# Attention scores with six of the nine bf16 products, alternate heads on opposite halves of the partitions, and other PSUM bank and instruction sizes

**Profile.** The page is one execution under the profiler, slowest core; times in us unless marked ns, Lnnn a source line. Parts: engine busy times, 40 slices in busy tenths (PEclk is TensorE's granted clock), DMA queues, the critical chain, the costliest instruction groups (busy, mean ns, idle before and its releaser), DMA issues.

```text
span 1430.1 us, 28127 instructions
## 1 busy us (share of the span) xinstructions
PE 1383.3 (97%) x8192; PEld 665.9 (47%) x8192; DVE 1179.5 (82%) x2890; ACT 780.1 (55%) x1028; POOL 159.9 (11%) x459
## 2 busy tenths in 40 slices
PE   4999999999699999999999999999999999999998
PEld 2666666666233332333323332332322467767776
DVE  7878877777988888888888888888888587777775
ACT  3433333333177777777777777777777633323332
POOL 3011111111211111111111111111111000000000
PEclk9999999999799999999999999999999999999999
DMA  6000000000101111111111111111112210111000
GB/s 192 1 23 12 13 23 23 23 23 23 56 32 49 48 50 56 50 48 47 47 47 47 48 50 52 53 49 47 47 47 66 57 34 25 33 33 32 24 8 16
DMA packets 47014, 59.18 MB, mean 41 GB/s; under 512 B 8928, under 2 KB 25184, under 8 KB 46944
## 3 DMA queue, kind: packets, MB, share of 16 engines
q1 hardware_dynamic: 46944, 58.35, 12.9%
HBM read 32.51 MB, written 25.43 MB: 41 GB/s over the span
## 4 chain that ended last, share of the span: by engine, by line
PE 89%; DVE 6%; issue 2%; DMA 1%; SPq 0%; ACT 0%; DVEq 0%; ACTq 0%
PE ps L763 20%; PE ps L903 17%; PE ps L866 17%; PE ps L887 15%; PE ps L750 14%; PE ps L720 2%; DVE mx L1234 1%; DVE X L1088 1%; PE ps L740 1%; PE ps L684 1%; PE ps L876 1%; DVE act L1076 1%; PE ps L727 0%; PE ps L757 0%; DMA o_parts<-ot 0%
## 5 line engine op out<-in xcount | busy, mean ns | idle before, releaser
L1234 DVE TENSOR_REDUCE mx<-ps 128x1 f32<-128x512 f32 x1024 | 640.2, 684 | 83.5 <-PE ps L866 78.1
L657 ACT ACTIVATE probs<-ps 128x1024 f32<-128x1024 f32 x512 | 501.6, 1019 | 189.8 <-PE ps L887 189.6
L866 PE MATMUL ps<-K,Q 96*128 96x512 bf16 x1008 | 389.0, 387 | 4.0 <-DVE mx L1234 4.0
L887 PE MATMUL ps<-Q,K 99*128 99x512 bf16 x1024 | 387.3, 381 | 0.3 <-ACT probs L657 0.3
L588 ACT ACTIVATE sg<-ps,unscale 128x512 f32<-128x512 f32 x256 | 173.8, 687 | 309.7 <-PE ps L763 282.1
L903 PE MATMUL ps<-probs,vh 128*32 128x512 f32 x2048 | 272.6, 604 | 0.6 <-ACT probs L657 0.6
L750 PEld LDWEIGHTS ps<-w,act 128*128 128x128 f32 x2048 | 247.9, 192 | 17.1
L866 PEld LDWEIGHTS ps<-K,Q 96*128 96x128 bf16 x1008 | 98.0, 97 | 332.3 <-DVE mx L1234 273.5
L750 PE MATMUL ps<-w,act 128*128 128x128 f32 x2048 | 249.0, 275 | 0.0
L1076 DVE SCALAR_TENSOR_TENSOR act<-ps,unscale,sg 128x512 f32<-128x512 f32 x256 | 183.3, 745 | 58.1 <-PE ps L763 17.9
L763 PE MATMUL ps<-x_hi,w_hi 128*128 128x512 f16 x512 | 194.9, 381 | 11.8 <-DVE act L1076 7.7
(11 more groups left out here) (88 smaller groups left out, 623.0 us busy)
## 6 DMA issues: line engine op xcount, KB each, us to landing
o_parts<-ot SPq DMA_DIRECT2D x64, 256.0 KB, 3.7
Q<-q_stack SPq DMA_DIRECT2D x64, 144.0 KB
K<-k_stack SPq DMA_DIRECT2D x192, 48.0 KB
att<-o_parts SPq DMA_DIRECT2D x16, 256.0 KB, 3.6
q_stack<-parts SPq DMA_DIRECT2D x24, 128.0 KB, 2.3
k_stack<-parts SPq DMA_DIRECT2D x24, 128.0 KB, 2.3
probs<-w_in SPq DMA_DIRECT2D x8, 256.0 KB, 4.7
rden<-rdens SPq DMA_DIRECT2D x8, 256.0 KB, 4.0
```

The costliest lines, as they stand in the source:

```text
L657: nc.scalar.activation(probs[:, kb % PSLOTS, :], score[kb % 2].rearrange("p a b -> p (a b)"), ACT.Exp, scale=SCALE).then_inc(probs_ready, 1)
L866: nc.tensor.matmul(maxps[bank], Q[0:FILLED, u, t * P:(t + 1) * P], K[0:FILLED, u, half * CH:(half + 1) * CH], start=True, stop=True).then_ ...
L887: last = nc.tensor.matmul(score[kb % 2][:, j, :], K[0:ROWS, u, kb * P:(kb + 1) * P], Q[0:ROWS, u, j * CH:(j + 1) * CH], start=True, stop=True)
L1234: nc.vector.tensor_reduce(mx[:, u % 2, i % 2, i // 2:i // 2 + 1], bank, AX_X, ALU.max).then_inc(max_read, 1)
```

**Old kernel.**

| | before |
|---|---|
| time, median of 3 runs | 1433.43 us (1431.8 to 1436.04) |
| the profiled execution's own time (span) | 1430.1 us |
| TensorE (PE) busy in the span | 1383.3 us, 97% |
| VectorE (DVE) busy | 1179.5 us, 82% |
| ScalarE (ACT) busy | 780.1 us, 55% |
| PE, 800 to 900 us | 100.00 of 100 us |
| DVE, 800 to 900 us | 88.33 of 100 us |
| ACT, 800 to 900 us | 73.78 of 100 us |
| granted TensorE clock, 800 to 900 us | 1.00 |
| chain that ended last | PE 89%, DVE 6%; L903 17%, L866 17%, L887 15% |
| DMA share of 16 engines, 800 to 900 us | 0.14 |

**Computes.**

```python
x = x + 0.5 * ffn(layernorm(x), Wr, W1, W2)          # 8 experts, top 2, F = 256
x = x + attn(layernorm(x), qkv_w, qkv_b, out_w, out_b)
x = x + 0.5 * ffn(layernorm(x), Wr, W1, W2)

# attn: B, T = 4, 1024; 16 heads of 8 dims
q, k = apply_rotary(q), apply_rotary(k)
scores = einsum('bhqd,bhkd->bhqk', q, k) * 8 ** -0.5
weights = softmax(scores, axis=-1)
attn = einsum('bhqk,bhkd->bhqd', weights, v) @ out_w + out_b
```

**Patch.** Of the nine products of parts the three smallest are dropped: six groups of 8 rows make 48 rows (51 with the maximum), written in this order by twice as many stores. A slot of Q and K now takes 64 partitions: heads 0 and 1 of each four lie on partitions 0 to 63, heads 2 and 3 on 64 to 127, so that head n's key scores and head n+2's max scores, neighbours in TensorE's program, read opposite halves. Max scores get two pairs of banks, and one reduction takes the maximum over 1024 scores (the second step, `whole_max`, goes away). Key scores get three single banks, shared with the transposed maxima, and each exponential takes 512 columns. The weighing moves behind the max score of its place in the loop, and the transposition ahead of the key score.

```diff
+K_PARTS = (0, 0, 0, 1, 1, 2)
+Q_PARTS = (0, 1, 2, 0, 1, 0)
+GROUPS = len(K_PARTS)
+STACK = GROUPS * HD
+ROWS = STACK + PARTS
+HALF = 64
...
-        Q = sb("Q", [P, QSLOTS, T], BF16)
-        K = sb("K", [P, QSLOTS, T], BF16)
+        Q_all = sb("Q", [P, QSLOTS // 2, T], BF16)
+        K_all = sb("K", [P, QSLOTS // 2, T], BF16)
+        Q = [Q_all[u // 2 * HALF:(u // 2 + 1) * HALF, u % 2, :] for u in range(QSLOTS)]
+        K = [K_all[u // 2 * HALF:(u // 2 + 1) * HALF, u % 2, :] for u in range(QSLOTS)]
...
-        score = [ps[:, 2 * s:2 * s + 2, :] for s in range(2)]
-        maxps = [ps[:, 4 + s, :] for s in range(3)]
+        score = [ps[:, SCORE_PLACE[i] % SCORE_BANKS, :] for i in range(HALVES)]
+        maxps = [ps[:, SCORE_BANKS + 2 * s:SCORE_BANKS + 2 * s + 2, :] for s in range(2)]
...
-                sp.dma_start(Q[0:STACK, u, :], q_part).then_inc(head_loaded[u], 16)
-                for j in range(PARTS):
-                    at = j * PARTS * HD
-                    sp.dma_start(K[at:at + PARTS * HD, u, :],
-                                 k_stack[bass.ds(n, 1), j, :, :].to_broadcast((PARTS, HD, T))).then_inc(head_loaded[u], 16)
+                for tile, stack in ((Q, q_stack), (K, k_stack)):
+                    sp.dma_start(tile[u][0:STACK, :],
+                                 stack[bass.ds(n, 1)].rearrange("n s t -> (n s) t")).then_inc(head_loaded[u], 16)
...
-                    nc.scalar.activation(probs[:, kb % PSLOTS, :], score[kb % 2].rearrange("p a b -> p (a b)"),
+                    nc.scalar.activation(probs[:, kb % PSLOTS, j * CH:(j + 1) * CH], score[i],
                                          ACT.Exp, scale=SCALE).then_inc(probs_ready, 1)
...
+                if half == 0:
+                    pe.wait_ge(max_read, KB * n + t - 1)
+                last = nc.tensor.matmul(maxps[t % 2][:, half, :], Q[u][0:STACK, t * P:(t + 1) * P],
+                                        K[u][0:STACK, half * CH:(half + 1) * CH], start=True, stop=True)
...
+                bank_free(n, SCORE_PLACE[i], row)
+                nc.tensor.matmul(score[i], K[u][0:ROWS, kb * P:(kb + 1) * P],
+                                 Q[u][0:ROWS, j * CH:(j + 1) * CH], start=True, stop=True).then_inc(scores_in_psum, 1)
...
-                nc.vector.tensor_reduce(mx[:, u % 2, i % 2, i // 2:i // 2 + 1], bank, AX_X, ALU.max).then_inc(max_read, 1)
+                nc.vector.tensor_reduce(mx[:, u % 2, t:t + 1], pair.rearrange("p a b -> p (a b)"), AX_X,
+                                        ALU.max).then_inc(max_read, 1)
```

More of the change, by code:

```diff
@@ L49 @@
 PARTS = 3
-STACK = PARTS * PARTS * HD
-FILLED = 96
-ROWS = FILLED + PARTS
+K_PARTS = (0, 0, 0, 1, 1, 2)
[4 more added lines that the diff above has]
+HALF = 64
 PAIRS = KB // 2
@@ L61 @@
 MT_AT = 7
-MAX_BANK = [(i + (i >= MT_AT) + (i == HALVES - 1)) % 3 for i in range(HALVES)]
-MT_BANK = MT_AT % 3
-FIRST_BANKS = 6
+SCORE_BANKS = 3
+PLACES = 18
+SCORE_PLACE = [i + (i >= MT_AT) for i in range(HALVES)]
+MT_BANK = MT_AT % SCORE_BANKS
+FIRST_PAIRS = 3
 W_OPS = 5
@@ L73, in at_least, with place_before @@
     eng.wait_ge(sem, count)
+def place_before(place, row):
+    if place >= SCORE_BANKS:
+        n, before = 0, place - SCORE_BANKS
+    else:
+        n, before = -1, place - SCORE_BANKS + PLACES
+    if before == PLACES - 1 or (before == MT_AT and not row):
+        before -= SCORE_BANKS
+    if before == MT_AT:
+        return n, None
+    return n, SCORE_PLACE.index(before)
 class Order:
@@ L109, in build @@
 def build(nc, x_in, qkv_w, qkv_b, v_b, out_w, out_b, wr_t, w1_in, w2_t, cos_t, sin_t, out):
-    q_stack = nc.dram_tensor("q_stack", (NH, PARTS, HD, T), BF16).ap()
-    k_stack = nc.dram_tensor("k_stack", (NH, PARTS, HD, T), BF16).ap()
+    q_stack = nc.dram_tensor("q_stack", (NH, STACK, T), BF16).ap()
+    k_stack = nc.dram_tensor("k_stack", (NH, STACK, T), BF16).ap()
     rdens = nc.dram_tensor("rdens", (NCH, H, CH), F32).ap()
@@ L182, in build @@
         vh = sb("vh", [P, 2, KB, VW])
-        mx = sb("mx", [P, 2, 2, KB])
+        mx = sb("mx", [P, 2, KB])
         negm = sb("negm", [P, 2, KB])
@@ L207, in build @@
         vpsum = ps[:, 7, :].rearrange("p (t h d) -> p t h d", t=TPC, h=H)
-        score = [ps[:, 2 * s:2 * s + 2, :] for s in range(2)]
-        maxps = [ps[:, 4 + s, :] for s in range(3)]
-        first_maxps = [ps[:, b, :] for b in range(FIRST_BANKS)]
-        mpsum = ps[0:PARTS * KB, 4 + MT_BANK, 0:P // 2].bitcast(BF16)
+        score = [ps[:, SCORE_PLACE[i] % SCORE_BANKS, :] for i in range(HALVES)]
+        maxps = [ps[:, SCORE_BANKS + 2 * s:SCORE_BANKS + 2 * s + 2, :] for s in range(2)]
+        first_maxps = [ps[:, 2 * s:2 * s + 2, :] for s in range(FIRST_PAIRS)]
+        mpsum = ps[0:PARTS * KB, MT_BANK, 0:P // 2].bitcast(BF16)
         opsum = ps[:, 7, :]
@@ L260, in build @@
         max_read = sem("max_read")
-        max_ready = sem("max_ready")
         mparts_ready = sem("mparts_ready")
@@ L311, in store_parts @@
             def store_parts(r, u):
-                for w, stack in ((0, q_stack), (1, k_stack)):
+                for w, stack, which in ((0, q_stack, Q_PARTS), (1, k_stack, K_PARTS)):
                     sp.wait_ge(lo_ready, 4 * r + 2 * u + w + 1)
-                    for i in range(PARTS):
-                        dst = stack[bass.ds(r * H, H), i, :, u * CH:(u + 1) * CH]
+                    for g, i in enumerate(which):
+                        dst = stack[bass.ds(r * H, H), g * HD:(g + 1) * HD, u * CH:(u + 1) * CH]
                         sp.dma_start(dst, parts[:, w, i, :]).then_inc(stored[w], 16)
@@ L325, in _ @@
             for w in range(2):
-                sp.wait_ge(stored[w], 16 * PARTS * (NCH - 1))
+                sp.wait_ge(stored[w], 16 * GROUPS * (NCH - 1))
             def load_head(r, u):
@@ L332, in load_head @@
                 at_least(sp, probs_used, PAIRS * (n - QSLOTS + 1))
-                q_part = q_stack[bass.ds(n, 1)].rearrange("n i d t -> n (i d) t").to_broadcast((PARTS, PARTS * HD, T))
-                sp.dma_start(Q[0:STACK, u, :], q_part).then_inc(head_loaded[u], 16)
-                for j in range(PARTS):
-                    at = j * PARTS * HD
-                    sp.dma_start(K[at:at + PARTS * HD, u, :],
-                                 k_stack[bass.ds(n, 1), j, :, :].to_broadcast((PARTS, HD, T))).then_inc(head_loaded[u], 16)
+                for tile, stack in ((Q, q_stack), (K, k_stack)):
+                    sp.dma_start(tile[u][0:STACK, :],
+                                 stack[bass.ds(n, 1)].rearrange("n s t -> (n s) t")).then_inc(head_loaded[u], 16)
             def load_mrow(r, u):
@@ L343, in load_mrow @@
                 sp.wait_ge(mrow_ready, n + 1)
-                sp.dma_start(Q[FILLED:ROWS, u, :].rearrange("p (t c) -> p t c", t=KB),
+                sp.dma_start(Q[u][STACK:ROWS, :].rearrange("p (t c) -> p t c", t=KB),
                              mrow[:, u % 2, :]).then_inc(mrow_loaded[u], 16)
@@ L361, in _ @@
             for w in range(2):
-                sp.wait_ge(stored[w], 16 * PARTS * NCH)
+                sp.wait_ge(stored[w], 16 * GROUPS * NCH)
             def head(r, u, load=True, rows=True):
@@ L454, in _ @@
             seq.then(nc.gpsimd.memset(vh[:], 1.0))
-            seq.then(nc.gpsimd.memset(Q[64:96, :, :], 0.0))
-            seq.then(nc.gpsimd.memset(K[64:96, :, :], 0.0))
-            nc.gpsimd.memset(K[96:P, :, :], 1.0).then_inc(stacks_ready, 1)
+            seq.then(nc.gpsimd.memset(K_all[32:HALF, :, :], 1.0))
+            nc.gpsimd.memset(K_all[HALF + 32:P, :, :], 1.0).then_inc(stacks_ready, 1)
             pool.wait_ge(stacks_ready, 1)
@@ L483, in max_parts @@
                 seq.start(PER * n + order0)
-                pool.wait_ge(max_ready, n + 1)
+                pool.wait_ge(max_read, KB * (n + 1))
                 at_least(pool, mT_in_psum, n - 1)
                 alone(pool)
-                seq.then(nc.gpsimd.tensor_scalar(negm[:, 0, :], mx[:, s, 0, :], -1.0, None, ALU.mult))
+                seq.then(nc.gpsimd.tensor_scalar(negm[:, 0, :], mx[:, s, :], -1.0, None, ALU.mult))
                 alone(pool)
@@ L567, in hi_part @@
                 sc.wait_ge(rot_sum, 2 * c + w + 1)
-                at_least(sc, stored[w], 16 * PARTS * c)
+                at_least(sc, stored[w], 16 * GROUPS * c)
                 nc.scalar.activation(parts[:, w, 0, :], qf[:, w, :], ACT.Copy).then_inc(hi_ready, 1)
@@ L650, in head @@
                 n = QSLOTS * r + u
[L651 to L656, removed]
-                    nc.scalar.activation(probs[:, kb % PSLOTS, :], score[kb % 2].rearrange("p a b -> p (a b)"),
+                for i in range(HALVES):
+                    kb, j = i // 2, i % 2
+                    if i == MT_AT and more:
+                        mrow_copy(r + (u + 1) // QSLOTS, (u + 1) % QSLOTS)
+                    sc.wait_ge(scores_in_psum, HALVES * n + i + 1)
+                    if i % 4 == 0:
+                        at_least(sc, probs_used, PAIRS * (n - 1) + i // 4 + 1)
```

(96 more changed lines are left out.)

**Predicted.** TensorE bound the head loop at 2.85 us a cycle; with overlap the others bind, at 2.5 us with waits. Saving 0.35 us in 256 cycles, about 88 us, less a few, gives 1350 us from 1433, range 1315 to 1400.

**After the run.** Faster: a run takes 4.3% less time than it did.

The changed kernel takes 1371.57 us (median of 4 runs, 1371.04 to 1372.73) against 1432.97 us before (median of 4, with one more run than the table above): ratio 0.9572, 95% interval 0.9558 to 0.9585, 61.4 us less. The profiled execution has a span of 1369.9 us beside 1430.1.

What follows compares the result with a forecast made beforehand.

Steps and rivals of the forecast that it cites:

- the overlap of the score matmuls: Head loop, TensorE: eight score matmuls, paired on separate halves, take 0.9 us, not 1.75; TensorE needs about 2.0 us a cycle.
- The ground that the prediction gave for the overlap: Head loop, weighing: its eight records take about 1.0 us together though each lasts about 0.6, hinting that separate parts work at once.
- VectorE (2.3 us): Head loop: two reductions of 1024 take about 2.3 us a cycle, where four reductions took 2.48.
- ScalarE (2.42 us): Head loop: exponentials of 512 take 2.2 us a cycle, a quarter of a head's copies adds 0.22, together 2.42.
- 2.5 us: Head loop: the new cycle, some waits included; saves 0.35 us in each of 256 cycles, about 88 us.
- a fixed cost: Head loop, VectorE: 0.08 us of the 0.62 us that each of the four old reductions takes.
- 0.55 us: Head loop, ScalarE: time put for a following exponential of 512; a single copy of 512 takes 0.60.
- spread these copies evenly over ScalarE's time: Head loop: copies `ot` and `mrow`, 0.87 us a head, counted as a quarter, 0.22 us, in each cycle.
- "a few" us: Doubled stores and edges of the loop: a few us lost to the stores and the shorter overlap, off the 88 saved.
- The strongest way to a slower kernel: Head loop: halves do not overlap, TensorE keeps 2.85 us, coarser hand-overs add 0.15 a cycle: 1472 us; slower, chance 0.09.
- The fall of the granted clock in TensorE's gaps: Head loop: a granted clock falling in TensorE's new gaps would also cost time; no size or separate chance given.

**Why the prediction was right, and where it missed.**

Three things stand in TensorE's program of the head loop: key scores (L887 before, L907 after, for ScalarE's exponentials), max scores (L866, L878 after, for VectorE's maxima) and the weighing of the values (L903, L921 after). A cycle is four key scores, four max scores and a weighing; a head has four cycles, and one of them also has the transposition of the maxima.

**The main cause is the overlap of the score matmuls.** The prediction said that a key score and a max score on opposite halves of the partitions run side by side, so that the eight of a cycle take 0.9 us and not 1.75. They do run in pairs: in the changed kernel the starts of a pair lie within 0.01 us of each other, where they were 0.22 us apart, and one pair starts about 0.22 us behind another unless it has to wait; the time fell from 1432.97 to 1371.57 us. The Trainium skill ("TensorEngine Tiling (Array Packing)", section Key Properties) says that different tiles of the array can load weights and multiply in parallel; the traces agree. Three runs separate this from the rest of the change. The kernel before with only the six products and the opposite halves takes 1375.12 us, against 1433.77 for the kernel before on the same chip; 52.4 of the 56.3 us that the loop gained are there already. The changed kernel with all heads on one half, with rows as few, has its score matmuls one behind the other again, 0.43 us apart at a granted clock of 0.50, so few rows alone do not pair them. The changed kernel with the nine products back on 96 and 99 rows, so without opposite halves, takes 1461.27 against 1434.34, at a granted clock of 1.00, with score matmuls 0.22 us apart and a cycle of 2.85 us. The new banks, the reduction over 1024, the exponentials of 512 columns and the new order thus cost 27 us alone, and beside the overlap they bring 3.6 us by the medians, with overlapping intervals of the two ratios (0.9573 to 0.9605, and 0.9558 to 0.9585). The ground that the prediction gave for the overlap was a hint only: its eight weighing matmuls that take 1.0 us together use four groups of columns on all 128 rows, not halves of the rows, and the 0.6 us of one stands on the page before and not in the row that it cited.

**The mechanism of the new limit was only half named.** The prediction expected VectorE (2.3 us) or ScalarE (2.42 us) to set the cycle, with some waiting, and took 2.5 us. The usual cycle is 2.47 us, but neither engine's rate sets it. It is a ring through three score banks: weighing 0.99 us, first key score 0.33, hand-over 0.10, its exponential 0.61, hand-over 0.05, fourth key score 0.39, next weighing. The fourth key score needs the bank that the first one, behind the weighing, has filled. With half of each of VectorE's reductions left out the time stays at 1370.81 us; with half of the one exponential in the ring left out as well, the cycle is 2.26 us and the time 1319.69 us. With the old banks and sizes, where the six products and the halves alone are new, VectorE does set the pace, 94% busy in a usual cycle of 2.49 us. So the new sizes take that bound away, and the ring stands behind it at nearly the same length. That the 2.5 us was near is partly luck: VectorE is close behind, with 2.42 us of work in a cycle, since a reduction over 1024 takes 1.21 us and not the 1.15 estimated; of the 0.08 us that the prediction put to a fixed cost, one reduction in place of two saves 0.03. An exponential of 512 in a row of four takes 0.515 us, not 0.55.

**The term that was mis-sized is the number of such cycles.** The prediction took 2.5 us for all 256. One in four, the one with the transposition of the maxima, takes 3.16 us, 0.69 above the usual; 64 of them make 44 us. Against that, the usual 2.47 us in place of 2.5 gives back 8 us in 256 cycles. So 256 x 2.5 = 640 us becomes 676; 672.8 was measured. The transposition takes a turn in the three score banks at place 7, and the key score behind it, the last before a weighing, then waits for exponential 5 and not 4. With the transposition one place later, a single constant, the kernel takes 1345.65 us: 26 of the 44 us come back. The rest is the copy of the weighed sum `ot` ahead of the first exponential (that cycle is 2.68 us) and the copy of `mrow` (2.51 us). The prediction had spread these copies evenly over ScalarE's time, but they stand in the ring.

**A gain ahead of the loop was overlooked.** The prediction took off "a few" us, 5 in its sum, for doubled stores and a shorter overlap at the edges. The stores cost nothing that can be seen: from the first normalised tile to the first weighing it is 377.4 to 379.3 us in the kernels with twelve stores of a chunk at the full clock, and 378.3 and 378.5 in the two with six. Behind the loop 2.1 us were lost, for a reason that no run shows. But by its first normalised tile the changed kernel is already 6.8 us ahead, by GpSimd's shorter memsets (last section), which the prediction did not look at, and the loop begins 6.0 us earlier. So 56.3 us from the loop and 6.0 ahead of it, less 2.1 behind it, make the 60.2 us between the two profiled executions, and 61.4 by the medians, where 83 had been forecast: 1371.57 us, inside the range of 1315 to 1400.

**The strongest way to a slower kernel** was that the halves do not overlap: 1472 us, from coarser hand-overs that add 0.15 us to each cycle. With the overlap taken away at full clock it was 1461.27 us, so the price was near, but by luck in part: the usual cycle has none of these waits (2.85 us), and the one with the transposition has them all (3.39). It did not happen. The fall of the granted clock in TensorE's gaps, named beside it, did not happen either, the clock being 1.00 in the loop.

**What to carry to other kernels.**

Two small-row matmuls that follow each other in TensorE's program should read different halves of the partitions; with the fewer rows that allow it, that placement was worth 52 of the 56 us gained in the loop here. Once the bound engine is faster, look for the ring, not for the next busiest engine: follow a buffer from the write that frees a successor to the read that frees it, with the long in-order operation between, and place exceptional work (a transposition, a copy) where that ring has slack. A constant such as the place of one transposition was worth 26 us.

**What the runs showed of the hardware.**

The granted clock can stay low though TensorE never rests. With all score matmuls on 48 and 51 rows of one half, the clock was 0.50 (1.2 GHz) from the start of the head loop to its end, some 1380 us, and the kernel took 2086.28 us. It had been 0.50 just before too (360 to 390 us), where TensorE waited in part, as it was from 385 to 390 us in the other kernels. With 96 and 99 rows, and the same banks, sizes and order, it was 1.00 from 400 us on, and so it was with 48 and 51 rows on opposite halves. This is the row of busy times of the same-half run from 1780 to 1790 us, where the loop has ended and matmuls on 128 rows follow:

```profile
1780.00:1790.00 10.00, 10.00 (x58) 5.99 (x57) 4.13 (x8) 5.22 (x7) 0.00 (x0) 1.00 0.41 114
```

The Trainium skill ("TensorE: Matmul & The Clock Gate", section What's actually happening) has a monitor set the clock by how busy TensorE has been of late. In this run TensorE was busy 200.00 of 200 us at a clock of 0.50, so being busy in the profile's sense did not raise it; between otherwise like runs it was the rows in use that differed. Whether the low clock comes from the few rows, and how this goes in other mixes of matmuls, no run here shows.

GpSimd's memsets held up VectorE at the start. Before, three of them of 3.5 us filled rows of Q and K; these are rows of the kernel before, and two small VectorE instructions, which take 0.17 us elsewhere, end where the memsets end:

```profile
7.55 3.15 DVE L1023 TENSOR_SCALAR row_max<-row_max 128x4 f32<-128x4 f32 x1
10.73 3.53 DVE L1024 TENSOR_SCALAR row_pow<-row_max 128x4 int32<-128x4 int32 x1
```

```profile
7.17 3.50 POOL L456 MEMSET K<- 32x4096 bf16 x1
...
10.73 3.51 POOL L457 MEMSET K<- 32x4096 bf16 x1
```

The changed kernel has two of 1.80 us, and there too the VectorE instruction ends where the second memset ends, at 7.3 us:

```profile
6.17 1.12 DVE L1041 TENSOR_SCALAR row_max<-row_max 128x4 f32<-128x4 f32 x1
```

```profile
5.46 1.80 POOL L473 MEMSET K<- 32x2048 bf16 x1
```

The first normalised tile `xn`, which needs VectorE, follows 2.9 to 3.6 us behind the last memset in every kernel: at 17.2 us in the two whose last memset ends at 14.2, at 13.6 and 13.7 in the two where it ends at 10.7 and 10.8, and at 10.4 to 10.9 in the four where it ends at 7.3. The first weighing starts at 395.7 us before and at 387.8 to 389.7 in these four. By this pattern the 6 us are the memsets'; no run changed them alone.
